# One VectorE instruction for the maxima of two score banks in a cross-attention and mixture-of-experts kernel

**Profiler page.** The page is one execution under the profiler, slowest core; times in us unless marked ns, Lnnn a source line. Parts: engine busy times, 40 slices in busy tenths (PEclk is TensorE's granted clock), DMA queues, the critical chain, the costliest instruction groups (busy, mean ns, idle before and its releaser), DMA issues.

```text
span 2704.8 us, 46784 instructions
## 1 busy us (share of the span) xinstructions
PE 2668.0 (99%) x15969; PEld 2195.6 (81%) x15969; DVE 1946.2 (72%) x3175; ACT 1555.9 (58%) x2951; POOL 1658.9 (61%) x1868
## 2 busy tenths in 40 slices
PE   7899999999999999999999999999999999999998
PEld 6678888888888888888888888888888888888887
DVE  6977777777777777777777777777777777655554
ACT  5656565555655565565565656565555655544443
POOL 5756666666656666566666566666566666655554
PEclk8889999999999999999999999999999999999999
DMA  6434433444433443433444433444333442333332
GB/s 167 115 103 117 127 105 120 123 123 116 120 116 113 126 123 113 129 110 114 127 116 131 121 117 107 129 120 127 116 106 111 127 123 87 96 107 114 106 104 82
DMA packets 298324, 314.95 MB, mean 116 GB/s; under 512 B 22227, under 2 KB 269395, under 8 KB 298091
## 3 DMA queue, kind: packets, MB, share of 16 engines
q1 hardware_dynamic: 297899, 311.87, 39.4%
q10 hardware_dynamic: 192, 0.10, 0.0%
HBM read 277.86 MB, written 33.69 MB: 115 GB/s over the span
## 4 chain that ended last, share of the span: by engine, by line
PE 95%; DVE 2%; issue 1%; POOL 1%; DMA 0%; ACT 0%; SPq 0%; POOLq 0%; DVEq 0%; ACTq 0%
PE ps_s L729 26%; PE ps_t L729 26%; PE ps_o L763 25%; PE ps_s L826 4%; PE ps_t L838 4%; PE ps_a L805 2%; PE ps_a L807 2%; PE ps_m L609 1%; PE ps_m L638 1%; PE ps_m L627 1%; DVE negmax L1230 1%; PE ps_m L682 0%; PE ps_m L700 0%; DVE Pt_lo L1112 0%; PE ps_m L715 0%
## 5 line engine op out<-in xcount | busy, mean ns | idle before, releaser
L1027 DVE SCALAR_TENSOR_TENSOR hf<-hf,ps_s 128x512 f32<-128x512 f32 x512 | 351.3, 686 | 358.8 <-ACT hf L852 357.6
L1263 POOL TENSOR_TENSOR wg_lo<-stage_w,wg_hi 128x512 fp32r<-128x512 f32 x256 | 332.4, 1298 | 375.7 <-ACT wg_hi L865 374.2
L858 ACT ACTIVATE h_hi<-ps_t 128x512 fp32r<-128x512 f32 x512 | 306.5, 599 | 421.8 <-DVE ps_t L1034 421.8
L852 ACT ACTIVATE hf<-ps_s 128x512 f32<-128x512 f32 x512 | 306.7, 599 | 404.6 <-PE ps_s L729 404.6
L1039 DVE TENSOR_TENSOR h_lo<-ps_t,h_hi 128x512 fp32r<-128x512 f32 x512 | 353.3, 690 | 218.6 <-ACT h_hi L858 209.9
L763 PE MATMUL ps_o<-h_lo,wd_hi 128*128 128x512 f32 x1024 | 400.1, 391 | 0.0
L763 PE MATMUL ps_o<-h_hi,wd_hi 128*128 128x512 f32 x1024 | 398.5, 389 | 0.9 <-DVE h_lo L1039 0.9
L763 PE MATMUL ps_o<-h_hi,wd_lo 128*128 128x512 f32 x1024 | 398.4, 389 | 0.0
L1034 DVE TENSOR_TENSOR ps_t<-hf,ps_t 128x512 f32<-128x512 f32 x512 | 356.5, 696 | 54.8 <-PE ps_t L729 3.8
L1263 POOL TENSOR_TENSOR wd_lo<-stage_w,wd_hi 128x512 fp32r<-128x512 f32 x256 | 330.5, 1291 | 98.6 <-ACT wd_hi L865 98.6
L1005 ACT ACTIVATE Pt<-ps_t 128x512 f32<-128x512 f32 x512 | 305.4, 598 | 136.6 <-PE ps_t L838 127.9
(11 more groups left out here) (214 smaller groups left out, 4729.6 us busy)
## 6 DMA issues: line engine op xcount, KB each, us to landing
stage_w<-in_L_ffn_w_gate_dram SPq DMA_DIRECT2D x256, 256.0 KB, 2.8
stage_w<-in_L_ffn_w_up_dram SPq DMA_DIRECT2D x256, 256.0 KB, 3.2
stage_w<-in_L_ffn_w_down_dram SPq DMA_DIRECT2D x256, 256.0 KB, 2.8
KTs<-d_k SPq DMA_DIRECT2D x93, 256.0 KB, 5.0
cwb<-d_cw SPq DMA_DIRECT2D x64, 256.0 KB, 3.6
QTs<-d_q SPq DMA_DIRECT2D x186, 64.0 KB, 2.8
X<-in_x_dram SPq DMA_DIRECT2D x32, 256.0 KB, 4.6
d_k<-kT_hi SPq DMA_DIRECT2D x16, 512.0 KB, 4.3
```

The costliest lines, as they stand in the source:

```text
L852: act.activation(hf[:], ps_g[:], ACT.Tanh, scale=0.5).then_inc(tanh_done, 1)
L858: act.activation(h_hi[f % FC][:], ps_u[:], ACT.Copy).then_inc(hh_done, 1)
L1027: dve.scalar_tensor_tensor(out=hf[:], in0=hf[:], scalar=1.0, in1=ps_g[:], op0=ALU.add, op1=ALU.mult).then_inc(gate_done, 1)
L1263: pool.tensor_tensor(lo[:], raw_weights(n), hi[:].bitcast(F32), ALU.subtract).then_inc(wl_done, 1)
```

**Old kernel.**

| | before |
|---|---|
| time, median of 3 | 2706.04 us (2704.44 to 2706.84) |
| profiled execution, its time / its span | 2707.02 us / 2704.8 us |
| PE busy | 2668.0 us (99%) |
| VectorE (DVE) busy | 1946.2 us (72%) |
| ScalarE (ACT) busy | 1555.9 us (58%) |
| GpSimd (POOL) busy | 1658.9 us (61%) |
| mean granted TensorE clock | 0.988 |
| maxima (L1230), 512 of them | 347.6 us, 681 ns each |

**Task.**

```python
# x [16, 256, 256]; fside, ctx [16, 256, 256]; 16 heads of 16; 8 experts, F = 1024
def xattn(x1, x2, mem, Wq, bq, Wk, bk, Wv, bv, Wp, bp):
    q = x1 @ Wq + bq                                  # [16, 256, 256]
    k = concat([x2 @ Wk + bk, mem], axis=1)           # 512 keys a batch
    v = concat([x2 @ Wv + bv, mem], axis=1)
    attn = softmax(einsum('bhqd,bhkd->bhqk', heads(q), heads(k)) * 16 ** -0.5)
    return merge(einsum('bhqk,bhkd->bhqd', attn, heads(v))) @ Wp + bp

def ffn(x):                                           # every expert for every token
    cw = softmax(x @ w_router) * softmax(x @ w_gating / 0.1)
    cw = cw / (sum(cw, -1) + 1e-9)
    h = silu(einsum('bsh,ehf->ebsf', x, w_gate)) * einsum('bsh,ehf->ebsf', x, w_up)
    return einsum('ebsh,bse->bsh', einsum('ebsf,efh->ebsh', h, w_down), cw)

x = x + xattn(layernorm(x), fside, ctx, ...)
x = x + ffn(layernorm(x))
```

**Modification.** The two score banks become halves of one PSUM tile, `ps_ss`. For scores 0 to 89 VectorE takes both maxima with one reduction over [128, 2, 512] in the odd step, and none in the even one; from score 90 on it takes one at a time as before. Before that point each score waits for all maxima of earlier pairs (j - j % 2), where it waited for all but the last one (j - 1). In GpSimd's list the block of step 12 that computes `rstd2` and `shift2` moves ahead of the split of the maxima.

```diff
-        ps_s = [pb(f"ps_s{i}", [P, NK]) for i in range(2)]
+        ps_ss = pb("ps_ss", [P, 2, NK])
+        ps_s = [ps_ss[:, i, :] for i in range(2)]
...
         def wait_scores_read(eng, j):

-            wait_for(eng, max_done.sem, j if j - AHEAD >= START else j - 1)
+            wait_for(eng, max_done.sem, j if j - AHEAD >= START else j - j % 2)
+
+        def max_of(j):
+
+            if j - j % 2 + 1 - AHEAD >= START:
+                return 1
+            return 2 if j % 2 == 1 else 0
...
                     d, i = item_at(step, AHEAD)
-                    if turn.has(d):
+                    n = max_of((turn.b + d) * STEPS + i) if turn.has(d) else 0
+                    if n > 0:
+                        first = i + 1 - n
                         turn.wait(dve, s_ps, d, i + 1)
-                        if i % 4 == 0:
+                        if first % 4 == 0:
                             turn.wait(dve, mq_l, d, i // 4 - 1)
-                        dve.tensor_reduce(negmax[:, (i // 4) % 2, i % 4:i % 4 + 1], score_bank((turn.b + d) * STEPS + i)[:], AX.X, ALU.max,
-                                          negate=True).then_inc(max_done.sem, 1)
+                        out_max = negmax[:, (i // 4) % 2, first % 4:i % 4 + 1]
+                        if n == 2:
+                            dve.tensor_reduce(out_max, ps_ss[:], AX.X, ALU.max, negate=True).then_inc(max_done.sem, 2)
+                        else:
+                            dve.tensor_reduce(out_max, score_bank((turn.b + d) * STEPS + i)[:], AX.X, ALU.max,
+                                              negate=True).then_inc(max_done.sem, 1)
...
             def body(turn):
                 for step in range(STEPS):
+                    if step == 12 and turn.has(-1):
+                        turn.wait(pool, ve2_done, -1, 2)
+                        turn.wait(pool, x2_done, -2, QT)
+                        pool.tensor_tensor(rstd2[:], ve2[:], neg_half[:], ALU.pow).then_inc(rstd2_done.sem, 1)
+                        turn.wait(pool, rstd2_done, -1, 1)
+                        pool.tensor_tensor(shift2[:], mv2[:, :, 2], rstd2[:], ALU.mult).then_inc(shift2_done.sem, 1)
...
-                    if step == 12 and turn.has(-1):
-                        turn.wait(pool, ve2_done, -1, 2)
-                        turn.wait(pool, x2_done, -2, QT)
-                        pool.tensor_tensor(rstd2[:], ve2[:], neg_half[:], ALU.pow).then_inc(rstd2_done.sem, 1)
-                        turn.wait(pool, rstd2_done, -1, 1)
-                        pool.tensor_tensor(shift2[:], mv2[:, :, 2], rstd2[:], ALU.mult).then_inc(shift2_done.sem, 1)
```

**Effect.** Run time went up by 0.72%.

| | before | after |
|---|---|---|
| time, median of 4 runs each | 2705.24 us (2703.76 to 2706.84) | 2724.04 us (2723.07 to 2728.29) |
| ratio | | 1.0072, 95% interval [1.006, 1.0084] |
| profiled execution, its span | 2704.8 us | 2726.5 us |
| first feed-forward matmul at | 161.5 us | 183.2 us |
| VectorE busy (whole span) | 1946.2 us | 1947.7 us |

What follows compares the result with a forecast made beforehand. VectorE was taken to bound the stretch before the feed-forward (about 24 to 164 us), the PE the remaining 2,540 us. Terms 6 - 5 + 2 = 3 us gained gave 2703 us, range 2695 to 2712.

Steps and rivals of the forecast that it cites:

- VectorE is the fullest engine, so less work on it is gained: Before the feed-forward: VectorE busy 120.05 of 140 us, the PE waiting for maxima; less VectorE work gains 6 us.
- The saving of 0.15 us a pair: Scores 0 to 89: joint maximum 1,205 ns against 1,354 ns for two; 6.7 us in all, 6 us of it gained.
- The pair's loop of 2.8 us: Before the feed-forward: maximum 1.2 us, two scores of 0.57, key matmul 0.46, plus handovers, against 3.1 us a pair.
- most pairs just fit: Before the feed-forward: the low part of 0.83 us and small work fill VectorE's gap within 3.1 us a pair.
- The way to the slower side that the prediction named: Before the feed-forward: loop through both banks, not VectorE, sets each pair at 3.3 us; 2714 us; chance of over 0.2% slower 0.17.
- The net cost of 3 us: Before the feed-forward: odd steps with projections or transposes lose 5 us, even steps give about 2 us back.
- The root's new place is worth nothing: GpSimd's root, moved in step 12: no gain, since GpSimd was said to have slack there.

**Why the prediction was wrong.**

**The main cause.** The kernel became 18.8 us slower where 3 us less was forecast. The change cut how far VectorE may lag behind the PE from two steps to one. Before it, the score of step s waited for the maximum of step s - 2; with both banks read at once, the even step's score waits for the maximum of step s - 1, which stands in VectorE's list behind the low part of the exponentials and the step's other work. With this wait alone, and each maximum taken by itself, the kernel took 2717.48 us, against 2697.95 us with the old wait (the root moved in both). From the kernel before to the changed one the PE's idle time before scores that the maxima end rose from 7.8 to 41.8 us. With both scores moved to the odd step, so that the lag is two steps again, it fell to 13.7 us and the kernel took 2703.04 us instead of 2724.04, joint instruction and all. With both scores in the even step, where the lag is one step, it took 2732.21 us.

**"VectorE is the fullest engine, so less work on it is gained": not borne out.** It was 87% busy in the stretch ahead of the feed-forward (120.05 of 137.5 us), but the PE was 85% busy (116.96 us), and the two waited for each other. After the change VectorE had 6.6 us less to do and 28.3 us more idle time.

**The saving of 0.15 us a pair: right in size, off the path.** The joint maximum was estimated at 1,205 ns and took 1,218, against 1,354 for two single ones, which is 6.1 us over 45 pairs. The Trainium skill (Advanced Engine Details and Errata, "The Read-Write Bubble") says that tiles of 512 or 1024 elements keep the overhead of an instruction small and that one instruction may read several PSUM banks. The trace agrees, with 136 ns saved for each instruction dropped. But 6 us were forecast to be gained by it, and behind the PE's new wait it lost time: with single maxima the kernel took 2717.48 us, with the joint one 2724.04 us (ratios 1.0044 [1.0029, 1.0059] and 1.0072 [1.006, 1.0084], intervals that just miss each other). With the joint maximum over half the keys (0.68 us) it was 2706.88 us.

**The pair's loop of 2.8 us, "most pairs just fit": the step that failed.** The prediction counted the maximum, two scores and a key matmul as one pair's way round PE and VectorE, found that this fits into the time that a pair had, and charged 5 us for odd steps with projections, less 2 for even ones. The loop also runs through VectorE's list: the transpose's part, then the maximum, then the PE's score, then the projection, for which VectorE waits again. In one such place the time between two of its parts grew from 3.51 to 5.04 us. Over the stretch the joint maxima stand 3.50 us apart ((179.7 - 25.6) / 44); before, the second maximum of the first pair began at 26.00 us and that of the 45th at 158.06, which is 3.00 us a pair. The way to the slower side that the prediction named, 3.3 us a pair and 2714 us, had the right sign and about half of the size. The net cost of 3 us for this was in fact 19.5 us for the wait rule by itself (2717.48 against 2697.95 us, both with the root moved), and some 6.8 us more with the longer instruction in it.

**"The root's new place is worth nothing": wrong.** The prediction saw slack in the feed-forward and missed the two places ahead of it. With GpSimd's root and shift moved alone the kernel took 2697.95 us against 2705.45. Before, ScalarE stood 5.7 us at two normalisations for a root that was ready to run but stood behind maxima's parts that were not. How this became 7.5 us is only partly known: of the 8.2 us by which the profiled stretch became shorter, 0.8 are idle time of the PE and 7.4 are the same 1,061 matmuls running quicker, at a granted clock of 0.88 instead of 0.81.

The sum that the runs give: 7.5 us gained by the root, 19.5 us lost by the lag, and 6.8 us lost by the joint instruction behind that wait (18.8 less 12.0, each against the kernel before timed beside it). This must add up to the 18.8 us measured, since each kernel is compared with the next, so the agreement is no check of its own. The last term compares runs of two occasions and is the least certain, and in another order the parts can come out otherwise: with the root put back into its old place the changed kernel took 2730.0 us, 4.6 us more than the changed kernel by the same reckoning, and the intervals of the two overlap.

Beside this stands the Trainium skill (Perfetto Trace Analysis, "Optimizing Tensor Performance", "Matmuls"): independent matmul groups should rotate through PSUM banks, so that reading one overlaps the next group's matmuls. The trace agrees: in the changed kernel, which gave up the rotation, the PE idles 34 us more before the scores. The kernel with both scores in the odd step (2703.04 us) adds to it that two banks filled and read as one can still do nearly as well here, if the next fill comes two steps after the read.

The clock does not explain the loss: 0.81 was granted before and 0.80 after in the stretch, and 1.00 in the feed-forward of both, and the PE's busy time in the stretch was 117.0 and 115.6 us; what grew by 23.0 us is its idle time. But the clock carries a part of the differences between the variants. With both scores in the odd step it was 0.86, and of the 25.2 us by which that profiled stretch is shorter than the changed kernel's, 19.2 us are idle time and 6.0 us quicker matmuls.

**What to carry to other kernels.**

Before merging two instructions of a consumer, count by how many steps the producer's next wait gets stricter, and walk the consumer's whole list up to the awaited instruction: everything in it joins the loop. If a merge frees both buffers at once, try to issue both producers together in the step of the merged read, so that the next fill comes as late after the read as it can: here that was 2703.04 us, against 2732.21 us with both one step earlier. And look for instructions whose inputs are ready and that stand in an in-order list behind one whose inputs are late: moving such a root alone gained 7.5 us.

**What the runs showed of the hardware.**

One maximum over two PSUM banks (128x1024 to 128x2) takes 1,218 ns, one over 512 elements of one bank 677 to 682 ns on average: 541 ns (1,218 less 677) for the second 512. Over [128, 2, 256] it takes 680 ns, as much as over 512 elements of one bank, so reading across the bank boundary cost nothing that shows. What stays open is whether the joint instruction is worth anything at all once the lag is restored: 2703.04 us (ratio 0.9987 [0.9977, 0.9997]) with it and both scores in the odd step, against 2697.95 us (0.9974 [0.9963, 0.9984]) with single maxima and alternating banks; the intervals overlap.
